# Two intermediate tensors laid out by halves of six phases, and one transfer for each half

## The edit

x2 becomes `[sample, half, row, 3 phases, channel, y]` and x3 `[sample, cg, half, row, 3 phases, 4 channels, y]`, where a half is three phases. A half's 63 (load) or 45 (store) partitions are then one range in SBUF and a regular pattern in DRAM, and `pass_conv` loads and stores a group with two DMAs instead of six. Counts in waits follow. The number of slots of X3 gets a name, `XS`, and is 2. A reload gathers a row from two places, in two runs of 1824 B. In `pass_inverse` row tile t holds the rows 2 r + t in place of 112 t + r: a partition's two rows stand side by side in x3, and one DMA for a group brings both, in 4 runs of 3648 B for each of 112 partitions. The table `G3` is ordered to suit, the output's rows are stored by every second one, and the addition on VectorE gets the half as one more dimension. The padding of x2 is written half by half, with 64 DMAs in place of 32. Unchanged lines are left out of the diff, but for the heads of some functions.

```diff
@@ -926,7 +926,7 @@
             def store(e, par, piece):
-                sp.dma_start(d["x2"][e, r0:r0 + H // 2, ph], XO[ONCE[t], par, t, ph]).then_inc(sem["stored"], 16)
+                sp.dma_start(d["x2"][e, ph // 3, r0:r0 + H // 2, ph % 3], XO[ONCE[t], par, t, ph]).then_inc(sem["stored"], 16)
@@ -961,8 +961,9 @@
-                    pool.dma_start(d["x2"][e, r0:r0 + n].rearrange("r p c y -> r (p c y)")
-                                   .rearrange("r (k v) -> (r k) v", k=8), zero[0:8 * n, :]).then_inc(sem["pads"], 16)
+                    for h in range(2):
+                        pool.dma_start(d["x2"][e, h, r0:r0 + n].rearrange("r p c y -> r (p c y)")
+                                       .rearrange("r (k v) -> (r k) v", k=4), zero[0:4 * n, :]).then_inc(sem["pads"], 16)
             def load_modes(e):
@@ -981,7 +982,7 @@
-            pool.wait_ge(sem["pads"], 2 * B * 16)
+            pool.wait_ge(sem["pads"], 4 * B * 16)
@@ -1184,17 +1185,17 @@
+    XS = 2
-    def rows_of(ph, first, n):
-        start = (P // 2) * (ph // 3) + 3 * first + ph % 3
-        return slice(start, start + 3 * n - 2, 3)
+    def rows_of(h, first, n):
+        return slice((P // 2) * h + 3 * first, (P // 2) * h + 3 * (first + n))
-        X3 = z.sb("X3", [P, 2, NB, CG, NY])
+        X3 = z.sb("X3", [P, XS, NB, CG, NY])
@@ -1217,14 +1218,14 @@
-        x3in, x3out = ([z.sem(f"{s}{k}") for k in range(2)] for s in ("x3in", "x3out"))
+        x3in, x3out = ([z.sem(f"{s}{k}") for k in range(n)] for s, n in (("x3in", 2), ("x3out", XS)))
-        row, sample2 = NP * C * NY, ROWS2 * NP * C * NY
-        blocks = bass.AP(d["x2"].tensor, 0, [[sample2, B], [C * NY, NP], [row, HR], [RB * row, NB], [1, C * NY]])
+        row, half2 = 3 * C * NY, ROWS2 * 3 * C * NY
+        blocks = bass.AP(d["x2"].tensor, 0, [[2 * half2, B], [half2, 2], [C * NY, 3 * HR], [RB * row, NB], [1, C * NY]])
@@ -1244,15 +1245,15 @@
             def load(e, cg):
-                for ph in range(NP):
-                    sp.dma_start(X2[rows_of(ph, 0, HR), cg % 4].rearrange("r b c y -> r b (c y)"),
-                                 blocks[e, ph, :, :, cg * CG * NY:(cg + 1) * CG * NY]).then_inc(x2in[cg % 4], 16)
+                for h in range(2):
+                    sp.dma_start(X2[rows_of(h, 0, HR), cg % 4].rearrange("r b c y -> r b (c y)"),
+                                 blocks[e, h, :, :, cg * CG * NY:(cg + 1) * CG * NY]).then_inc(x2in[cg % 4], 16)
             def store(e, cg):
-                for ph in range(NP):
-                    rows = rows_of(ph, PADR, RB)
-                    sp.dma_start(d["x3"][e, :, cg, ph].rearrange("(b r) c y -> r b (c y)", r=RB),
-                                 X3[rows, cg % 2].rearrange("r b c y -> r b (c y)")).then_inc(x3out[cg % 2], 16)
+                for h in range(2):
+                    sp.dma_start(d["x3"][e, cg, h].rearrange("(b r) k c y -> (r k) b (c y)", r=RB),
+                                 X3[rows_of(h, PADR, RB), cg % XS].rearrange("r b c y -> r b (c y)"))\
+                      .then_inc(x3out[cg % XS], 16)
@@ -1278,8 +1279,8 @@
-            for k in range(2):
-                sp.wait_ge(x3out[k], B * (64 * NP))
+            for k in range(XS):
+                sp.wait_ge(x3out[k], B * (256 // XS))
@@ -1357,7 +1358,9 @@
-                    act.dma_start(XR[:, cg % 2, t], d["x3"][e, t * R:t * R + R, cg]).then_inc(x3in[cg % 2], 16)
+                    act.dma_start(XR[:, cg % 2, t].rearrange("r (h k) c y -> r h (k c y)", h=2),
+                                  d["x3"][e, cg, :, t * R:t * R + R].rearrange("h r k c y -> r h (k c y)"))\
+                       .then_inc(x3in[cg % 2], 16)
@@ -1393,7 +1396,7 @@
-                    act.wait_ge(x2in[cg % 4], e * (32 * NP) + 16 * NP * (cg // 4 + 1))
+                    act.wait_ge(x2in[cg % 4], e * 64 + 32 * (cg // 4 + 1))
@@ -1409,8 +1412,8 @@
-                            for k in range(2):
-                                act.wait_ge(x3out[k], prev * (64 * NP) + 64 * NP)
+                            for k in range(XS):
+                                act.wait_ge(x3out[k], prev * (256 // XS) + 256 // XS)
@@ -1458,7 +1461,7 @@
-                    dve.wait_ge(x2in[cg % 4], e * (32 * NP) + 16 * NP * (cg // 4 + 1))
+                    dve.wait_ge(x2in[cg % 4], e * 64 + 32 * (cg // 4 + 1))
@@ -1468,12 +1471,12 @@
-                    after(dve, x3out[cg % 2], e * (64 * NP) + (16 * NP) * (cg // 2))
+                    after(dve, x3out[cg % XS], e * (256 // XS) + 32 * (cg // XS))
-                        last = dve.scalar_tensor_tensor(out=X3[rows, cg % 2, b0:b1, k, 0:NY - h], in0=conv[:, :, h:],
+                        last = dve.scalar_tensor_tensor(out=X3[rows, cg % XS, b0:b1, k, 0:NY - h], in0=conv[:, :, h:],
@@ -1534,7 +1537,7 @@
-        X3 = z.sb("X3", [R, NLG, T, LG // CG, NP, CG, NY])
+        X3 = z.sb("X3", [R, NLG, LG // CG, 2, T, 3, CG, NY])
@@ -1551,9 +1554,9 @@
             def load(e, lg):
-                for t in range(T):
-                    sp.dma_start(X3[:, lg, t], d["x3"][e, t * R:t * R + R, lg * (LG // CG):(lg + 1) * (LG // CG)])\
-                      .then_inc(xin[lg], 16)
+                sp.dma_start(X3[:, lg].rearrange("r g h t k c y -> r (g h) (t k c y)"),
+                             d["x3"][e, lg * (LG // CG):(lg + 1) * (LG // CG), :, 0:H]
+                             .rearrange("g h (r t) k c y -> r (g h) (t k c y)", t=T)).then_inc(xin[lg], 16)
             def load_modes(e, par):
@@ -1640,14 +1643,15 @@
-                            dve.wait_ge(xin[lg], i * 64 + (32 * par + 32))
+                            dve.wait_ge(xin[lg], i * 32 + (16 * par + 16))
-                                    OUT[:, par, t, :, 2 * cp + c].rearrange("p (y k) -> p k y", k=NP),
-                                    PS[0:R, 4 + 2 * (cp % 2) + t, c * WY:c * WY + WY].rearrange("p (k y) -> p k y", k=NP),
-                                    X3[:, lg, t, k // 2, :, 2 * (k % 2) + c, :], ALU.add)
+                                    OUT[:, par, t, :, 2 * cp + c].rearrange("p (y h k) -> p h k y", h=2, k=3),
+                                    PS[0:R, 4 + 2 * (cp % 2) + t, c * WY:c * WY + WY]
+                                    .rearrange("p (h k y) -> p h k y", h=2, k=3),
+                                    X3[:, lg, k // 2, :, t, :, 2 * (k % 2) + c, :], ALU.add)
@@ -1661,7 +1665,7 @@
-                            pool.dma_start(d["out"][i * 2 + par, t * R:t * R + R, y0:y0 + W // STORES, :],
+                            pool.dma_start(d["out"][i * 2 + par, t::T, y0:y0 + W // STORES, :],
@@ -1693,7 +1697,7 @@
-        out_rows = rows if name == "1" else np.arange(H).reshape(T, H // 2)
+        out_rows = rows if name == "1" else np.arange(H).reshape(H // 2, T).T
@@ -1805,7 +1809,7 @@
-    for name, shape in (("x1", (B, H, W, C)), ("x2", (B, ROWS2, NP, C, NY)), ("x3", (B, ROWS3, NCG, NP, CG, NY)),
+    for name, shape in (("x1", (B, H, W, C)), ("x2", (B, 2, ROWS2, 3, C, NY)), ("x3", (B, NCG, 2, ROWS3, 3, CG, NY)),
```

## The program it belongs to

```python
# --- layer 1 (conv_preact) ---
x = x + _L1_conv_ref(_gn(x), L1_conv_R_real, L1_conv_R_imag, L1_conv_W, L1_conv_b)
# --- layer 2 (conv_preact) ---
x = x + _L2_conv_ref(_gn(x), L2_conv_W, L2_conv_b)
# --- layer 3 (conv_preact) ---
x = x + _L3_conv_ref(_gn(x), L3_conv_R_real, L3_conv_R_imag)
```

## Baseline

| | us |
|---|---|
| median of 3 runs (lowest to highest) | 7663.99 (7660.89 to 7664.87) |
| the profiled execution | 7663.49 |
| its span, first to last instruction | 7661.9 |
| spectral stage | 3236 to 4390 |
| convolution stage | 4390 to 6640 |
| inverse stage | 7005 to 7662 |

### Its profile

The page is one execution under the profiler, slowest core; times in us unless marked ns, Lnnn a source line. Parts: engine busy times, 40 slices in busy tenths (PEclk is TensorE's granted clock), DMA queues, the critical chain, the costliest instruction groups (busy, mean ns, idle before and its releaser), DMA issues. The chain is left out here.

```text
span 7661.9 us, 116173 instructions
## 1 busy us (share of the span) xinstructions
PE 6444.6 (84%) x37856; PEld 4546.0 (59%) x37856; DVE 5716.2 (75%) x11641; ACT 4376.5 (57%) x7334; POOL 326.7 (4%) x275
## 2 busy tenths in 40 slices
PE   5999999899999999499999778888888888635998
PEld 2555555555555555377777557677776776623444
DVE  8999999999999997456667666666666666366666
ACT  4888988898889889322222245555555555201221
POOL 0000000000000000100000000000000000000111
PEclk9999999999999999699999889999998999667999
DMA  1111111221212221656666666666666666399999
GB/s 83 74 74 74 74 74 74 74 76 72 78 74 79 77 77 38 186 170 204 203 209 208 197 181 170 174 174 166 181 165 174 171 173 176 110 324 274 357 354 338
DMA packets 821591, 1190.25 MB, mean 155 GB/s; under 512 B 204693, under 2 KB 661765, under 8 KB 807989
## 3 DMA queue, kind: packets, MB, share of 16 engines
q1 hardware_dynamic: 754998, 931.27, 39.2%
q10 hardware_dynamic: 47104, 142.37, 6.8%
q0 software_dynamic: 18944, 110.24, 3.6%
HBM read 723.33 MB, written 460.39 MB: 154 GB/s over the span
## 5 line engine op out<-in xcount | busy, mean ns | idle before, releaser
L462 PE MATMUL a_PS<-a_H,a_band 128*128 128x448 f32 x5120 | 2117.9, 569 | 273.9 <-DVE a_H L564 188.8
L462 PEld LDWEIGHTS a_PS<-a_H,a_band 128*128 128x128 f32 x5120 | 989.7, 199 | 1245.1 <-issue 1020.1
L1302 PE MATMUL d_PS<-d_N,d_Bd 128*128 128x304 f32 (+1 forms) x4096 | 1168.8, 441 | 375.6 <-DVE d_X L1476 320.9
L1476 DVE SCALAR_TENSOR_TENSOR d_X<-d_PS,d_X 64x304 f32<-64x304 f32 (+3 forms) x2048 | 919.3, 449 | 583.0 <-DMA tmp_x<-d_X 322.7
L1302 PEld LDWEIGHTS d_PS<-d_N,d_Bd 128*128 128x128 f32 x4096 | 829.4, 209 | 649.7 <-issue 363.7
L377 ACT ACTIVATE a_L<-a_PS,a_eps 128x896 f32<-128x896 f32 x1024 | 1023.7, 1000 | 296.2 <-PE a_PS L462 295.7
L1399 ACT ACTIVATE d_N<-d_X,d_cf 128x37 f32<-128x37 f32 (+1 forms) x1536 | 700.7, 529 | 476.5 <-PE d_PS L1302 235.2
L386 ACT ACTIVATE a_X<-a_L,a_alp 128x224 f32<-128x224 f32 x1024 | 819.9, 801 | 18.2 <-DVE a_L L573 18.2
L1152 DVE SCALAR_TENSOR_TENSOR c_XO<-c_PS,c_XC 128x192 f32<-128x192 f32 (+2 forms) x1504 | 444.6, 425 | 305.8 <-PE c_PS L1019 305.8
L571 DVE TENSOR_TENSOR a_L<-a_L 128x1792 f32<-128x1792 f32 x256 | 517.2, 2020 | 181.5 <-ACT a_L L377 181.5
L1647 DVE TENSOR_TENSOR e_OUT<-e_PS,e_X 112x228 f32<-112x228 f32 x1024 | 424.2, 547 | 218.0 <-PE e_PS L1601 182.6
(11 more groups left out here) (191 smaller groups left out, 8214.6 us busy)
## 6 DMA issues: line engine op xcount, KB each, us to landing
d_X<-tmp_x SPq DMA_DIRECT2D x768, 187.0 KB
a_X<-in_x SPq DMA_DIRECT2D x32, 3584.0 KB, 11.8
c_XC<-tmp_x SPq DMA_DIRECT2D x224, 512.0 KB, 4.4
tmp_x<-d_X SPq DMA_DIRECT2D x768, 133.6 KB, 3.9
tmp_x<-c_XO SPq DMA_DIRECT2D x192, 532.0 KB, 5.1
d_XR<-tmp_x ACTq DMA_DIRECT2D x256, 399.0 KB, 6.0
e_X<-tmp_x SPq DMA_DIRECT2D x128, 798.0 KB, 14.8
tmp_x<-a_X SPq DMA_DIRECT2D x32, 3136.0 KB, 11.6
```

Of the source, the lines that this page charges most:

```text
L462: last = pe.matmul(PS[:, 2 * (j % 2) + k, 0:2 * W], band[:, pos, :], Hb[:, u % 2, level, y1:y1 + HALF, :].rearrange("p y c -> p (y c)"), s ...
L1302: last = pe.matmul(PS[:, 2 * (c % 2) + k, 0:(b1 - b0) * NY], Bd[:, c * 2 + s, :], N2[:, c % 4, b0:b1, s:s + NY], start=(s == 0), stop=(s = ...
L1476: last = dve.scalar_tensor_tensor(out=X3[rows, cg % 2, b0:b1, k, 0:NY - h], in0=conv[:, :, h:], scalar=0.0, in1=X2[rows, cg % 4, b0:b1, k, ...
```

## Timing with the edit

New time over old: 0.9748, so faster.

The changed kernel takes 7467.07 us (median of 4 runs, 7465.56 to 7480.93) against 7663.58 us, 0.9748 of the time before, interval 0.9731 to 0.9765. The profiled execution took 7467.44 us, with a span of 7465.9 us. From the first load of x2 to the first load of modes in the inverse stage (convolution stage and mixing) it went from 2614.4 to 2405.8 us, -208.6; the inverse stage from 657.1 to 671.9, +14.8; the stages ahead of them gave 2.2 us.

What follows compares the result with a forecast made beforehand. The prediction took seven nearly full DMA engines to bound the convolution stage's rounds; -164 (15 samples) - 19 (sample 0) + 10 (inverse stage) = -173 us gave 7490 us, range 7400 to 7625.

Steps and rivals of the forecast that it cites:

- Engines of a load: Convolution stage: a 63-partition load of x2 uses 9 DMA engines for 7, taking 6.25 us a round for 8.05.
- Rival 1: Convolution-stage loads stay on seven engines, so only SP's part goes: 7620 us; chance 0.09.
- SP: SP's queue, convolution stage: 4 issues for 12, 3.3 us or 9.6 as now, under the engines' time, so no bound.
- Rival 2: No change: SP's issue time goes with the pieces and SP was the bound; 7655 to 7675 us; chance 0.08.
- The sum of a round: Convolution stage, per four-channel group: loads 6.25, stores 2.9, reloads 4.5, halved runs 0.4, together 14.05 us; 14.3 taken.
- Slots: zero: X3's slots in the convolution stage: two before and after, so no effect on the time.
- Per sample: Convolution stage: 8.6 us less in four rounds and 2.3 in the fifth, 10.9 a sample, times 15: -164 us.
- The fifth: Fifth round of a sample, convolution stage: an earlier store removes TensorE's 2.27 us of idle time.
- the clock: TensorE in the convolution stage: a gap costs another 2.5 us at the lower clock level; left to the range.
- Inverse stage: One load for two with halved runs, 14336 more packets: at most 16 us, +10 us taken.
- Rival 3: Reloads and inverse stage: halved runs cost 0.73 of whole ones, kernel 61 us slower, 7725 us; chance 0.06.
- Pads: POOL's queue, padding of x2: 32 more issues at 0.495 us, zero cost; 6 us, once, without cover.

Runs made afterwards that it cites:

- e5: The changed kernel with four slots of X3 in place of two; 7372.89 us.
- e3: The changed kernel with each half's load of x2 cut along the blocks into three, six a group, each still 63 partitions; 7476.06 us.
- e1: The changed kernel with its loads of x2 cut again into six of 21 partitions, three apart, stores still merged; 7599.33 us.
- e11: The changed kernel, two slots, with SP issuing the stores of a round before its loads; 7431.17 us.
- e6: The changed kernel with the inverse stage's x3 loaded one row tile at a time, in runs of 1824 B; 7525.06 us.
- e4: The changed kernel with each half's load of x2 cut into 48 and 15 partitions, for 16 and 15 engines; 7565.39 us.

## Review

### Why the prediction came out as it did

The forecast was 7490 us, in a range of 7400 to 7625; the kernel took 7467.07.

**Engines of a load: as forecast.** Nine, not seven or sixteen: 0.63 of the engines where 0.6 was written, and the count of 4 B packets above. 1537 packets in 5.5 us are 280 a us, where the forecast used 302. Rival 1 is out.

**SP: no bound afterwards, price wrong.** I took 0.75 to 0.85 us for an issue, or a time that goes with the pieces. Neither held: 0.285 us for 945 pieces. It changed nothing, as SP was costed under the engines. Rival 2 is out: pieces are as many, and the rounds shortened by 2.67 us.

**The sum of a round: too high, and with it the reading behind it.** I added the times of loads, stores and reloads on the same engines to 14.05 us, and took them to be nearly full. The rounds came to 13.78, so the forecast of 14.3 looks near, but that is luck in part: e5 runs 12.4 on the same engines where this sum makes 13.05, so packet times overlap more than I allowed for, and the round of the changed kernel was set by the landing of a store in a kernel of two slots. Loads of 63 partitions made that landing earlier (15.0 us in e3 for 17.6 in e1, with the reservation above), and so does another order (11.2 in e11); with more slots (e5) it comes later and no longer sets the round. The 0.4 us a round for the halved reloads did not show: q10 took 58.6 us of engine time for a MB before (20.6% x 16 x 1600/89.99) and 56.3 after (21.4% x 16 x 1300/79.03). "Slots: zero" was true of the change, which left two; what I did not see is that they had become the price. Whether the seven engines of the kernel before were full, no run here shows.

**Per sample: -12.1 us for -10.9.** A sample of the middle took 137.1 us and takes 125.0 (5113.44 to 5238.43). The four rounds gave 10.65 for 8.6. The fifth gave 0.82 where I wrote 2.3: its idle time did go (TensorE is busy 14.53 of 14.54 us), but 95 matmuls fall in it where 76 did, and 291 for 307 in the four; the five together gave 11.47 for 10.9. Sample 0 gave 14 us for 19; its rounds did not get below the 10 us that I had named. The rounds of the middle made up for that, and the clock, which I had left to the range, has a part in them: TensorE's 56 us less of busy time over the stage. How large a part was not separated.

**VectorE's wait for stores: as forecast**, 118.4 us for "below 120" (from 278.7, in a stretch that is as long relative to the stage), and TensorE's idle time 153 us less for "some 150".

**Inverse stage: +14.8 us for +10**, near the bound of 16, where 14.8 x 16/14336 is 16.5 ns a packet for the 18. By the nine other runs (+16.8 to +23.5) the price is over the bound and the 18 ns too low. VectorE's addition with one dimension more is busy 424.05 us for 424.21: zero, as said. Rival 3 did not come: at f = 0.73 the inverse stage alone would have grown by 120 us. e6 shows that the price rises for runs still shorter.

**Pads: a step missed, without cost.** I had POOL issue the modes of sample 1 at 3270.0 us and VectorE find them landed at 3275. POOL's queue after, from 3236 us, and then VectorE:

```profile
3236.46 31.05 POOL L965 DMA_DIRECT2D tmp_x<-c_zero  x64 [0.29 <-POOL c_zero L959]
3267.50 0.67 POOL L971 DMA_DIRECT2D c_UT<-tmp_y  x1
3279.32 0.67 POOL L971 DMA_DIRECT2D c_UT<-tmp_y  x1 [11.14 <-issue]
```

```profile
3283.64 0.18 DVE L1105 TENSOR_TENSOR c_UT<-c_UT,c_cst 1x32 f32<-1x32 f32 x1 [5.01 <-DMA c_UT<-tmp_y]
```

The pads took 31.05 us, close to the 31.7 of the price, but the second issue of modes came 11.14 us after the first had ended, and VectorE waited 5.01 us. The cover was gone, near the 6 us that I had named for that case; from SP's first load in the spectral stage (L922) to the first load of x2 it took 1152.1 us for 1152.6, so the delay was made up within it. Why POOL stood still for 11 us no run here shows.

### What to carry to other kernels

When a transfer is reshaped, ask first how many of its partitions are outermost and how many of the engines that feeds, and then whether the engines meet in one half of the partitions: the step from 7 to 9 engines came with 133 us of the stage (e1 to the changed kernel), from 9 to 16 on the same 64 partitions lost 98 us, and 16 over both halves gained 143, in a kernel that does not yet load the right second half. Adding up the busy times of packets overstated here how full an engine is; whether engines or buffers hold a queue up is found out sooner by doubling the buffers. Here one number, four slots for two, gave 94 us more, nearly half of what the whole change had given (196.5).

### What the runs showed that I had not expected

- SP's time for an issue: 750 ns for 21 partitions three apart, 848 to 867 for 15 three apart, but 273 to 368 ns for 45 to 128 partitions in a row, whatever the number of pieces (315 to 1920). The step of three is what is left as the cause: e4's loads of 15 partitions in a row, with as many partitions and pieces as the stores of 15 three apart, take 371 ns at the shortest, and the merged stores, on 15 engines too, 327.
- Sixteen engines on 64 partitions: 54.3 ns for a packet that takes 36 to 38 ns otherwise.
- TensorE's clock as a second gain: beside the 153 us of waiting taken away in the stage, 56 us of its matmuls' time went, with the granted clock at 0.93 for 0.90.
- A pause of 11.14 us on POOL's queue behind 64 DMAs of padding, where it was 9.97 us behind 32, put down there to TensorE.
